# First attention of a two-layer transformer: queries stored in runs of eight inside each tile, undone by permutation matrices

**Trace summary.** The page is one execution under the profiler, slowest core; times in us unless marked ns, Lnnn a source line. Parts: engine busy times, 40 slices in busy tenths (PEclk is TensorE's granted clock), DMA queues, the critical chain, the costliest instruction groups (busy, mean ns, idle before and its releaser), DMA issues. The chain is left out here.

```text
span 1685.8 us, 29898 instructions
## 1 busy us (share of the span) xinstructions
PE 1393.7 (83%) x9458; PEld 1218.5 (72%) x9490; DVE 1083.8 (64%) x2636; ACT 905.4 (54%) x2255; POOL 544.1 (32%) x761
## 2 busy tenths in 40 slices
PE   3899999999999999997699995689899985019970
PEld 3788988888888889887499995567777774018860
DVE  6566666666676767665555555589989984804433
ACT  4555555555555555554534445577777774405530
POOL 3121313223232213131356650354444440450016
PEclk7899999999999999999699997889999997559985
DMA  3000000000000000000500000764444307023324
GB/s 122 8 13 1 20 1 19 0 19 0 19 0 4 15 0 19 0 1 11 190 14 26 12 0 32 213 75 58 50 50 50 50 1 202 26 100 101 106 85 136
DMA packets 75036, 77.77 MB, mean 46 GB/s; under 512 B 6448, under 2 KB 71136, under 8 KB 74976
## 3 DMA queue, kind: packets, MB, share of 16 engines
q1 hardware_dynamic: 71136, 66.52, 17.2%
q0 software_dynamic: 3840, 10.49, 2.1%
HBM read 51.82 MB, written 25.17 MB: 46 GB/s over the span
## 5 line engine op out<-in xcount | busy, mean ns | idle before, releaser
L421 POOL TENSOR_TENSOR l0a_probs<-l0a_probs,a_inverse 128x128 f32<-128x128 f32 x64 | 25.6, 400 | 548.8 <-DVE a_inverse L725 548.8
L1367 ACT ACTIVATE a_probs<-a_score,a_shift 128x128 f32<-128x128 f32 (+3 forms) x256 | 134.2, 527 | 53.5 <-DVE a_shift L1436 53.5
L630 ACT ACTIVATE l0a_probs<-a_score,a_shift 128x128 f32<-128x128 f32 (+3 forms) x256 | 134.6, 528 | 48.2 <-DVE a_shift L720 48.2
L733 DVE TENSOR_TENSOR a_pT_lo<-a_turn,a_pT_hi 128x384 fp32r<-128x384 f32 (+1 forms) x192 | 114.8, 599 | 22.1 <-ACT a_pT_hi L640 22.1
L640 ACT CAST a_pT_hi<-a_turn 128x384 fp32r<-128x384 f32 (+1 forms) x192 | 97.3, 511 | 51.1 <-PE a_turn L512 43.6
L1447 DVE TENSOR_TENSOR a_pT_lo<-a_turn,a_pT_hi 128x384 fp32r<-128x384 f32 (+1 forms) x192 | 111.9, 594 | 19.1 <-ACT a_pT_hi L1378 18.7
L691 DVE SCALAR_TENSOR_TENSOR a_qT_lo<-a_proj,a_bias_all,a_qT_hi 128x256 fp32r<-128x256 f32 x128 | 79.1, 665 | 69.3 <-ACT a_qT_hi L614 69.3
L1432 DVE TENSOR_REDUCE a_peak<-a_score 128x1 f32<-128x128 f32 (+3 forms) x256 | 118.7, 484 | 4.3 <-PE a_score L1281 4.3
L716 DVE TENSOR_REDUCE a_peak<-a_score 128x1 f32<-128x128 f32 (+3 forms) x256 | 118.5, 483 | 3.8 <-PE a_score L505 3.2
L614 ACT ACTIVATE a_qT_hi<-a_proj,a_bias_all 128x256 fp32r<-128x256 f32 x128 | 74.9, 686 | 74.7 <-PE a_proj L47 74.5
L1266 POOL TENSOR_SCALAR a_probs<-a_probs,a_inverse 128x256 f32<-128x256 f32 (+2 forms) x192 | 109.7, 588 | 0.0
(11 more groups left out here) (277 smaller groups left out, 5095.5 us busy)
## 6 DMA issues: line engine op xcount, KB each, us to landing
l_qs<-qk_parts SPq DMA_DIRECT2D x56, 128.0 KB, 4.7
l_ks<-qk_parts SPq DMA_DIRECT2D x56, 128.0 KB, 9.0
slot_rows<-all_zero_row SPq DMA_DIRECT2D x1, 6144.0 KB, 19.9
qk_parts<-p_parts SPq DMA_DIRECT2D x16, 384.0 KB, 3.0
e_rows<-slot_rows SPq DMA_DIRECT2D x48, 128.0 KB, 2.0
slot_outs<-e_outs SPq DMA_DIRECT2D x48, 128.0 KB, 1.7
l1f_w_lo<-in_L_ffn_w_dram SPq DMA_DIRECT2D x4, 1408.0 KB, 12.0
all_x<-in_L_attn_x_dram SPq DMA_DIRECT2D x4, 512.0 KB, 5.6
```

Of the source, the lines that this page charges most:

```text
L630: last = act.activation(probs[u % 2][:, TRI[i]:TRI[i] + (i + 1) * P], score_bank[bank][:, col:col + (i + 1) * P], ACT.Exp, bias=shift[:, u ...
L733: dve.tensor_tensor(pT[1][:, at:at + width], turn_bank[group % 2][:, 0:width], f32(pT[0][:, at:at + width]), ALU.subtract).then_inc(turn_r ...
L1367: last = act.activation(probs[u % 4][:, TRI[i]:TRI[i] + (i + 1) * P], score_bank[bank][:, col:col + (i + 1) * P], ACT.Exp, bias=shift[:, u ...
```

**Old kernel.**

| what | value |
|---|---|
| time, median of 3 runs | 1687.51 us (1683.53 to 1691.28) |
| span of the profiled execution | 1685.8 us |
| TensorE matmul busy | 1393.7 us (83%) |
| VectorE busy | 1083.8 us (64%) |
| ScalarE busy | 905.4 us (54%) |
| GpSimd busy | 544.1 us (32%) |

**Task.**

```python
h, dh = (16, 128)
scale = 1.0 / np.sqrt(dh)
q = (x @ Wq + bq).reshape(b, h, t, dh)                      # no transpose: see below
k = (x @ Wk + bk).reshape(b, t, h, dh).transpose(0, 2, 3, 1)
v = (x @ Wv + bv).reshape(b, t, h, dh).transpose(0, 2, 1, 3)
logits = jnp.einsum('bhtd,bhds->bhts', q, k) * scale
mask = jnp.triu(jnp.full((t, t), -jnp.inf), k=1)
weights = jax.nn.softmax(logits + mask, axis=-1)
out = jnp.einsum('bhts,bhsd->bhtd', weights, v)
out = out.transpose(0, 2, 1, 3).reshape(b, t, h * dh)
return out @ Wo + bo                                         # added to x
```

**Modification.**

`qT` keeps its size and its tiles of 128 queries. Inside a tile the place of query t*16 + c (t from 0 to 7 within the tile) becomes c*8 + t: a job writes eight results in a row (32 bytes), then steps to the next tile, 512 bytes on. The rows of scores and probabilities inside a tile are permuted alike. The causal mask is added through a permutation matrix instead of the identity, and the transposes of the probabilities use a permutation matrix instead of the identity, which puts the queries back in order. Two more constants are built by GpSimd at the start.

```diff
+CH, RUN = 16, 8
@@ constants_phase
-            pool.wait_ge(zeroed, 3)
+            pool.memset(to_order[:, :], 0.0).then_inc(zeroed, 1)
+            pool.memset(from_order_bf[:, :], 0.0).then_inc(zeroed, 1)
+            pool.wait_ge(zeroed, 5)
...
+            turned = to_order[:, :].rearrange("p (t c) -> p t c", c=CH)
+            pool.affine_select(out=turned, in_=turned, compare_op=ALU.not_equal, fill=1.0, base=0,
+                               pattern=[[-1, RUN], [-RUN, CH]], channel_multiplier=1).then_inc(shaped, 1)
+            back = from_order_bf[:, :].rearrange("p (c t) -> p c t", t=RUN)
+            pool.affine_select(out=back, in_=back, compare_op=ALU.not_equal, fill=1.0, base=0,
+                               pattern=[[-1, CH], [-CH, RUN]], channel_multiplier=1).then_inc(shaped, 1)
@@ scores
-                    last = pe.matmul(out[:, i * P:], ident_bf[:, :], causal_bf[:, :], start=False, stop=True)
+                    last = pe.matmul(out[:, i * P:], from_order_bf[:, :], causal_bf[:, :], start=False, stop=True)
@@ turn
-                                            probs[u % 2][:, TRI[i] + k * P:TRI[i] + (k + 1) * P], ident[:, :])
+                                            probs[u % 2][:, TRI[i] + k * P:TRI[i] + (k + 1) * P], to_order[:, :])
@@ evacuation, of a Q job
-                out = tuple(x[:, :].rearrange("p (t c) -> p t c", c=CH)[:, :, c] for x in qT)
-                pieces.append((out, bank[:, c % 2 * 256:c % 2 * 256 + 256], bias_all[:, 0, c:c + 1]))
+                out = tuple(x[:, :].rearrange("p (g c t) -> p g c t", c=CH, t=RUN)[:, :, c, :] for x in qT)
+                src = bank[:, c % 2 * 256:c % 2 * 256 + 256].rearrange("p (g t) -> p g t", t=RUN)
+                pieces.append((out, src, bias_all[:, 0, c:c + 1]))
```

More of the change, by code:

```diff
@@ L71, in both, with constants_phase @@
     return tuple(t[index] for t in pair)
-def constants_phase(nc, x_dram, x_loaded, x_sb, ident, ident_bf, causal_bf):
+def constants_phase(nc, x_dram, x_loaded, x_sb, ident, ident_bf, causal_bf, to_order, from_order_bf):
     with ExitStack() as ctx:
@@ L101, in _ @@
                                channel_multiplier=1).then_inc(shaped, 1)
-            pool.wait_ge(shaped, 3)
+            turned = to_order[:, :].rearrange("p (t c) -> p t c", c=CH)
[4 more added lines that the diff above has]
+                               pattern=[[-1, CH], [-CH, RUN]], channel_multiplier=1).then_inc(shaped, 1)
+            pool.wait_ge(shaped, 5)
 LN_SIGNALS = ("chain", "var_ready", "std_ready", "scale_ready", "xn_ready", "turned_ready", "high_ready", "low_ready")
@@ L238 @@
 UNITS = 2 * BATCH
-CH = H0 * DH0 // P
+assert CH == H0 * DH0 // P and CH * RUN == P
 QTOK = SEQ // CH
@@ L330, in start, with attention0_phase @@
             sp.dma_start(self.wq_raw[c], Wq.rearrange("(k p) n -> p k n", p=P)[:, :, cols]).then_inc(loaded, 16)
-def attention0_phase(nc, loads, x_sb, xnT, ident, ident_bf, causal_bf, Wk, Wv, Wo):
+def attention0_phase(nc, loads, x_sb, xnT, ident, to_order, from_order_bf, causal_bf, Wk, Wv, Wo):
     with ExitStack() as ctx:
@@ L1957, in two_layers @@
         causal_bf = m.sb("causal_bf", [P, P], BF16)
+        to_order = m.sb("to_order", [P, P])
+        from_order_bf = m.sb("from_order_bf", [P, P], BF16)
         zero_row = m.sb("zero_row", [P, 1, DM])
@@ L1967, in two_layers @@
         ln_signals = [m.sem("ln_" + name) for name in LN_SIGNALS]
-        constants_phase(nc, x, x_loaded, x_sb, ident, ident_bf, causal_bf)
+        constants_phase(nc, x, x_loaded, x_sb, ident, ident_bf, causal_bf, to_order, from_order_bf)
         with ExitStack() as layer:
@@ L1975, in two_layers @@
                                 loads=lambda sp: loads.start(sp, Wq, bq, Wk, bk, Wv, bv, Wo, bo))
-                attention0_phase(nc, loads, x_sb, xnT, ident, ident_bf, causal_bf, Wk, Wv, Wo)
+                attention0_phase(nc, loads, x_sb, xnT, ident, to_order, from_order_bf, causal_bf, Wk, Wv, Wo)
             begin_zero_rows(nc, zero_row, rows_dram, rows_zeroed)
```

**Forecast.** TensorE was taken as the limit in most of the first attention, with Q-job waits to win: 26 us of waits plus 1 us of slow matmuls, less about 0.7 us on GpSimd, about 26 us; 1661.5 us, range 1653 to 1674.

**Effect.** Change in run time: -1.6%.

| | before | after |
|---|---|---|
| time, median | 1689.18 us (1683.53 to 1691.28) | 1660.35 us (1657.90 to 1663.67) |
| profiled execution, span | 1685.8 us | 1661.9 us |
| ratio | 1 | 0.9837, 95% interval 0.9819 to 0.9855 |

The kernel became 28.8 us faster by the medians (1689.18 - 1660.35); the ratio, 1.6%, makes it 27.5 us. The median before is now of four runs. The two profiled executions lie 23.9 us apart (1685.8 - 1661.9).

The account below looks back on a forecast made before the run.

Parts of the forecast that it names:

- What bounds the kernel there: First attention: TensorE is the limit, except in Q jobs, where it waits 30.5 us for VectorE's low-part writes.
- The size of the writes: Q job writes in runs of eight go at the contiguous rate: 350 to 400 ns on ScalarE, 450 to 480 on VectorE.
- The round trip: Q jobs: from first high write to next matmul, 2.45 us falls by about 0.9 us.
- The waits: TensorE's waits for the low part, before Q projections and scores: 26 of the 30.5 us go.
- The slow matmul after a wait: Matmuls in the Q-job stretch that start slowly after a wait: 1 us more gained.
- The four more instructions on GpSimd: At the start, ahead of the first barrier: about 0.7 us lost.
- The permuted mask and transposes: Mask and transposes in attention keep their shapes and should cost the same.
- The sum: Whole kernel: about 26 us faster, 1661.5 us; chance of faster by over 0.5% 0.9.
- The strongest counter-argument: Q writes: 32-byte runs no faster, or each costs a start; waits stay, about 1688 us; chance within 0.5% 0.08.

**Why the prediction was right.**

The main cause: with the results of a Q projection written 64 bytes apart, ScalarE took 686 ns and VectorE 666 ns for 256 of them, one engine after the other, and TensorE waited 30.5 us in 43 places for the PSUM bank to be read. In runs of eight the writes take 472 and 480 ns, and TensorE waits 6.3 us in 12 places; the kernel went from 1689.18 to 1660.35 us. With the old addresses put back and all else as changed it took 1687.64 us, 1.0003 of the time before, and the waits were 29.8 us. With the old addresses kept and only 160 of the 256 results written, the writes took 522 and 498 ns, the waits were 9.1 us, and the time was 0.9879 of that before: what counts is how long the writes take.

**What bounds the kernel there: right.** The prediction took TensorE to be the limit in most of the first attention, with waits for the low part in the Q jobs as the only part to be won. The engines' busy time fell by 20 us on ScalarE and 23 us on VectorE over the kernel; that counted only where TensorE waited for it. The prediction did not mistake it for the gain, which it took from the waits.

**The size of the writes: the rate was right, ScalarE's length was mis-sized.** It held that runs of eight go at the contiguous rate. They do: the 256 results took 472 ns on ScalarE, where an exponential of 256 columns in a row takes 475 ns, and 480 ns on VectorE, where the same operation takes 480 ns on 256 columns in a row in the last stage of the kernel. For VectorE the prediction had estimated 450 to 480 ns. For ScalarE it had estimated 350 to 400 ns, from a plain copy of 384 columns (476 ns); but this write is an activation with a bias, and that takes longer: K's, of 512 columns in a row, had 687 ns before, where a plain copy of 512 had 587 ns. The row of the like operation should have been taken. So ScalarE's write became 214 ns shorter and not 300.

**The round trip: mis-sized, in part by the same step.** The way from the first high write to the next matmul in the bank was forecast to fall by 0.9 us; it fell by 0.64 us (2.45 to 1.81). The measured lengths alone would give 0.80 us, for two writes on each engine (2 x (214 + 186) ns). But the two writes of an engine overlap, and the longer ones more: two on ScalarE took 1.18 us together where each took 0.69, and now 0.84 us where each takes 0.47 us.

**The waits: right.** Of the 30.5 us that TensorE waited for the low part, 26 were forecast to go; 24.2 went. That they closed with the smaller cut too can be worked out: they averaged 0.7 us (30.5 over 43), and a cut of 0.64 us leaves little of that. The waits left before projections are 0.4 us each (4.5 over 11).

**The slow matmul after a wait: mis-sized, and for another reason.** The prediction had 1 us for matmuls that start slowly after a wait. The first matmuls of the Q projections took hardly less: 76.7 us for 256 of them before, 76.0 after, between 40 and 800 us. What came back is overlap, 2.3 us: a score or a projection that no longer waits starts while the matmul before it still runs. A score that stood 0.93 us behind four transposes, 0.33 of them counted as a wait, now stands 0.36 us behind them.

**The clock: a term that the prediction did not have.** In the 6.7 us from the first scores on, the granted clock was 0.50 in the profiled execution before and 1.00 in the one after, and the same matmuls took 6.25 and 3.40 us. With runs of two the clock fell there for 3.4 us, and the kernel still took 0.9858 of the time before; whether the change keeps the clock up is not shown.

**The four more instructions on GpSimd: mis-sized.** The prediction took off 0.7 us for them. They move ScalarE's table load from 3.31 to 3.75 us, but layer norm waits for the loaded x in any case, and the first K projection starts at 26.66 us where it was 26.62. Over all traces here, with and without them, it starts between 26.52 and 26.79 us, so no cost can be seen.

**The permuted mask and transposes: right.** They were taken to cost nothing; a transpose has 272 ns with the permutation and 273 ns with the identity.

**The sum: right, by errors that cancel.** 26 us was forecast; the medians differ by 28.8 us, and the ratio makes it 27.5. Up to the first expert product the two traces differ by 28.1 us: 24.2 less waiting for the low part, 2.3 more overlap, about 3 by the clock and 0.9 elsewhere, less 2.3 of other waits that grew. Behind it about 4 us are lost again. So a smaller cut of the round trip and other waits that grew stand against a clock that nobody had forecast, overlap and nothing paid at the start; that the total came so close is luck in part. The strongest counter-argument, that 32 bytes in a row are written no faster, fell to the measured 472 and 480 ns.

**What the cost hangs on** was open at the prediction, which took it from the difference between spread and contiguous rows. With all else equal, single results 8 bytes apart took 482 and 481 ns and the kernel 0.9855 of the time before; 16 bytes apart they took 691 and 677 ns and the kernel 1.0009. The loss sets in between these two steps. It fits all layouts that it hangs on whether two results that follow each other share 16 bytes, but a rule by their distance alone, from 8 to 16 bytes, would fit as well: no run tells the two apart. The page SBUF - State Buffer of the Trainium skill, in the note on cachelines in its section on the DMA port swizzle, has lines of 16 bytes in which two hits are needed for full rate; by that rule, the two runs agree. Its further statement that one can stride four fp32 for free does not agree: that is 16 bytes, and cost 209 ns on ScalarE (691 - 482) and 196 ns on VectorE (677 - 481). The page Vector Engine (DVE) Microarchitecture Reference of the Trainium skill, section 5.2 on measured stream behaviour, asks for runs of two or more adjacent words that start on an 8-byte boundary; by that rule single results 8 bytes apart should be slow, and here the measured 481 ns decides against it.

What stays open: why the projection stage of the second layer took 4 us more in the one profiled execution; whether the 3 us of the clock belong to the change; and what a step of 12 bytes or a pair that straddles a multiple of 16 bytes costs, which would tell shared 16 bytes from mere distance. In every fast layout here the results lay two and more to 16 bytes.

**What to carry to other kernels.**

When an engine evacuates PSUM into SBUF with a stride, let at least two 4-byte results that follow each other land in the same 16 bytes: pairs, or steps of 8 bytes, wrote as fast as runs of eight. If one operand's place can be permuted, look for the matmuls that already multiply by an identity, as a transpose or an added mask: a permutation matrix in its place undid the order here at no cost that could be measured (ratio 1.0003). Price the gain by the waits of the engine that sets the pace and by the row of the very same operation, not by the busy time that falls: here the busy time of two engines fell by 43 us in sum, and the time by 28.8 us, most of it the 24.2 us that TensorE waited less.

**What the runs showed of the hardware that was not expected.**

- A write of 256 float32 results a partition into SBUF loses its rate between steps of 8 and of 16 bytes, on ScalarE (482 to 691 ns) and on VectorE (481 to 677 ns) alike, and does not get slower at 64 bytes (686 and 666 ns). From 160 to 256 results, each one 64 bytes from the last cost 1.7 ns more on ScalarE and 1.75 ns on VectorE, where from 256 to 512 one in a row cost 0.85 and 1.05 ns.
- The penalty is almost all in the write: VectorE kept 651 of its 666 ns when it read one source in runs and still wrote spread.
- Breaks in the addresses are nearly free: 128 pairs in place of 32 runs of eight cost 15 ns on ScalarE (487 against 472) and 2 ns on VectorE (482 against 480).
- A wait cost TensorE more than its counted idle time, for the matmul behind it did not overlap with the one before: at one place 0.33 us counted and 0.57 us lost.
